# A perceiver layer: the first value chunk is loaded ahead of the last context chunk

### What does this kernel compute?

```python
x = x + matmul(fake_quant(layernorm(x)), fake_quant(ctx_4096))      # 8-bit grid, per batch
x = x + attention(layernorm(x))     # qkv = h @ attn_qkvw + b, 32 heads of 64, softmax, @ attn_ow + ob
x = x + ffn(layernorm(x))           # h @ W_base.T + b_base + top-2 of 8 rank-16 adapters
```

### What does the change do?

The last context pair is taken out of SyncE's loop. Between its two chunks the four pieces of value chunk 0 are loaded, into a buffer of their own that lies where `w_lo` is (the low part is formed in place); the first piece of q goes between the second and third piece of the last context chunk, the rest of q behind it. The buffers are laid out anew: `ctx_raw` now lies over `raw` and `attT_hi`/`attT_lo`, and q's high part goes to `q0_hi`, over the attention's output tensors, so that the value chunk stays in `w_hi`/`w_lo` for batch 1. TensorE does all of batch 0's value products, with the last context chunk and q's high products of batch 0 between and behind them, then the transpositions of batch 1, then the value products of batch 1 and the rest of q. The value sums go to banks 6 and 7.

```diff
+        with nc.sbuf_tensor("ctx_raw", [P, CTX_SLOTS, PIECE], fp32) as ctx_raw:
+            pass
+        raw = sb("raw", [P, PIECES, PIECE])
+        with nc.sbuf_tensor("q0_hi", [P, PIECES, PIECE], f32r) as q0_hi:
+            pass
         attT_hi = sb("attT_hi", [P, KT, B * T], f32r)
         attT_lo = sb("attT_lo", [P, KT, B * T], f32r)
-        raw = sb("raw", [P, PIECES, PIECE])
...
-        with nc.sbuf_tensor("ctx_raw", [P, CTX_SLOTS, PIECE], fp32) as ctx_raw:
+        w_hi = sb("w_hi", [P, PIECES, PIECE], f32r)
+        with nc.sbuf_tensor("v0_raw", [P, PIECES, PIECE], fp32) as v0_raw:
             pass
-        w_hi = sb("w_hi", [P, PIECES, PIECE], f32r)
         w_lo = sb("w_lo", [P, PIECES, PIECE], f32r)
...
-            for j in range(PIECES):
-                straight_piece(qkv_pieces, 0, j)
...
-            for c in (1, 2):
-                for i in range(PIECES):
-                    halves_piece(c, c, i)
+            last_pair = B * CH // 2 - 1
+            for slot in range(PIECES):
+                next_ctx_piece(last_pair, slot)
+            for j in range(PIECES):
+                straight_piece(qkv_pieces, 0, j, v0_raw)
+            for slot in range(PIECES, CTX_SLOTS):
+                if slot == PIECES + 2:
+                    halves_piece(1, 1, 0)
+                next_ctx_piece(last_pair, slot)
+            for i in range(1, PIECES):
+                halves_piece(1, 1, i)
+            sp.dma_start(qk_bias[:, :], qk_bias_in).then_inc(qk_bias_done, 16)
+            for i in range(PIECES):
+                halves_piece(2, 2, i)
...
 # ScalarE
-            ctx_quantise(28)
-            ctx_quantise(30)
...
-            act.wait_ge(ctx_odd, CTX_PIECES // 2 - 2)
-            split(0, 0)
-            split(0, 1)
+            for j in range(PIECES):
+                split(0, j)
+            ctx_quantise(28)
+            split(1, 0)
+            ctx_quantise(30)
+            split(1, 1)
+            split(1, 2)
             ln_root(4, 1)
-            split(0, 2)
-            split(0, 3)
+            split(1, 3)
             xT_round(4, 1)
...
 # VectorE
-            ctx_quantise(29)
             x1_update(1, 2)
-            ctx_quantise(31)
...
+            for j in range(PIECES):
+                split(0, j)
+            ctx_quantise(29)
+            ctx_quantise(31)
             x1_update(1, CH - 1)
             dve.wait_ge(x1_stats, 2 * CH)
             ln_start(4, 1)
-            split(0, 0)
             ln_finish(4, 1)
             dve.wait_ge(xn_turned, 4)
             normalise(1)
-            split(0, 1)
             xT_rest(4, 1)
-            split(0, 2)
-            split(0, 3)
...
 # TensorE
-            pe.wait_ge(x1_ready, 2 * CH - 1)
-            pe.wait_ge(xT_ready, 4)
-            for j in range(PIECES):
-                pe.wait_ge(w_hi_ready, j + 1)
-                tokens_piece(xT_hi, xT_lo, j, SET_B, (0,), closes=False, products=HIGH)
-                if j == 2:
-                    turn_xn(4, 1)
-            for j in range(PIECES):
-                piece_ready(0, j)
-                tokens_piece(xT_hi, xT_lo, j, SET_B, (0,), products=LOW)
-                if not j:
-                    pe.wait_ge(xT_ready, 8)
-                tokens_piece(xT_hi, xT_lo, j, SET_B, (1,)).then_inc(w_used, 1)
-            pe.wait_ge(x1_ready, 2 * CH)
-            features_piece(1, 0)
-            features_piece(1, 1)
-            pe.wait_ge(v_stored, B)
-            features_piece(1, 2)
-            features_piece(1, 3)
+            pe.wait_ge(xT_ready, 4)
+            v0_high(0)
+            v0_high(1)
+            v0_low(0)
+            v0_high(2)
+            v0_low(1)
+            v0_high(3)
+            v0_low(2)
+            pe.wait_ge(x1_ready, 2 * CH - 2)
+            ctx_piece(1, CH - 1, ctx_bank(CH - 1), 0)
+            ctx_piece(1, CH - 1, ctx_bank(CH - 1), 1)
+            v0_low(3)
+            pe.wait_ge(x1_ready, 2 * CH - 1)
+            q0_high(0, 0)
+            ctx_piece(1, CH - 1, ctx_bank(CH - 1), 2)
+            ctx_piece(1, CH - 1, ctx_bank(CH - 1), 3)
+            q0_high(1, 0)
+            pe.wait_ge(x1_ready, 2 * CH)
+            q0_high(2, 0)
+            turn_xn(4, 1, range(0, 2))
+            q0_high(3, 0)
+            turn_xn(4, 1, range(2, 4))
+            for j in range(PIECES):
+                pe.wait_ge(xT_ready, 4 + j + 1)
+                tokens_piece(xT_hi, xT_lo, j, SET_V0, (1,)).then_inc(w_used, 1)
+            for i in range(PIECES):
+                q0_high(i, 1)
+                piece_ready(1, i)
+                features_low(i, 0)
+                features_low(i, 1).then_inc(w_used, 1)
```

More of the change, by code:

```diff
@@ L124, in perceiver_layer @@
         SCORES, PROBST, ATT = 4, 6, 7
+        SET_V0 = 6
         x_in_done = [sem(f"x_in_done{b}") for b in range(B)]
@@ L196, in ctx_bank, with turn_bank @@
         def ctx_bank(n):
-            return SET_A if n % 2 else SET_B
+            return SET_B if n % 2 else SET_A
+        def turn_bank(k, i):
+            return 4 + (i % 2 if k == 4 else i)
         def columns(n):
@@ L217, in _, with next_ctx_piece, straight_piece @@
                 ctx_piece(1, slot)
-            sp.dma_start(qk_bias[:, :], qk_bias_in).then_inc(qk_bias_done, 16)
-            with sp.Fori(1, B * CH // 2) as pair:
+            def next_ctx_piece(pair, slot):
+                sp.wait_ge(ctx_odd if slot % 2 else ctx_even, (pair - 1) * PIECES + slot // 2 + 1)
+                ctx_piece(2 * pair + slot // PIECES, slot)
+            with sp.Fori(1, B * CH // 2 - 1) as pair:
                 for slot in range(CTX_SLOTS):
-                    sp.wait_ge(ctx_odd if slot % 2 else ctx_even, (pair - 1) * PIECES + slot // 2 + 1)
-                    ctx_piece(2 * pair + slot // PIECES, slot)
-            def straight_piece(source, c, j):
+                    next_ctx_piece(pair, slot)
+            def straight_piece(source, c, j, place=raw):
                 width = source.shape[-1] // 2
@@ L229, in straight_piece @@
                     part = slice(h * width, (h + 1) * width)
-                    sp.dma_start(raw[:, j, part], source[c, j, :, part]).then_inc(weights_in[j], 16)
+                    sp.dma_start(place[:, j, part], source[c, j, :, part]).then_inc(weights_in[j], 16)
             def weight_piece(source, c, w, j):
@@ L235, in weight_piece @@
                 straight_piece(source, c, j)
-            for j in range(PIECES):
-                straight_piece(qkv_pieces, 0, j)
             def halves_piece(c, w, i):
                 pair, half = i // 2, i % 2
-                sp.wait_ge(w_ready, (w - 1) * PIECES + i + 1)
+                if isinstance(w, int) and w == 1:
+                    sp.wait_ge(ctx_odd if i % 2 else ctx_even, (B * CH // 2 - 1) * PIECES + i // 2 + 1)
+                    sp.wait_ge(w_hi_ready, i + 1)
+                else:
+                    sp.wait_ge(w_ready, (w - 1) * PIECES + i + 1)
                 for h in range(2):
@@ L291, in _ @@
             pool.wait_ge(ctx_used, CTX_PIECES)
-            pool.wait_ge(w_hi_ready, PIECES)
+            pool.wait_ge(w_hi_ready, 2 * PIECES)
             pool.dma_start(rows[:, 0, :], v_bias_in.partition_broadcast(P)).then_inc(row_in[0], 16)
@@ L363, in xT_round @@
                     act.activation(xT_hi[:, 4 * i:4 * i + 4, b * T:(b + 1) * T],
-                                   ps[:, 4 + i, :].rearrange("p (k t) -> p k t", k=4), ACT.Copy)\
+                                   ps[:, turn_bank(k, i), :].rearrange("p (k t) -> p k t", k=4), ACT.Copy)\
                        .then_inc(xT_hi_ready, 1)
@@ L402, in split @@
                     act.wait_ge(w_used, used)
-                if width == PIECE:
+                if isinstance(w, int) and w == 0:
+                    dst, src = w_hi[:, j, :], v0_raw[:, j, :]
+                elif isinstance(w, int) and w == 1:
+                    act.wait_ge(ctx_odd if j % 2 else ctx_even, CTX_PIECES // 2 - PIECES // 2 + j // 2 + 1)
+                    dst, src = q0_hi[:, j, :], raw[:, j, :]
+                elif width == PIECE:
                     dst, src = w_hi[:, j, :], raw[:, j, :]
@@ L447, in att_round @@
                    .then_inc(att_hi_ready, 1)
-            act.wait_ge(ctx_odd, CTX_PIECES // 2 - 2)
-            split(0, 0)
-            split(0, 1)
+            for j in range(PIECES):
[5 more added lines that the diff above has]
+            split(1, 2)
             ln_root(4, 1)
-            split(0, 2)
-            split(0, 3)
+            split(1, 3)
             xT_round(4, 1)
-            for j in range(PIECES):
-                split_next(0, j)
             act.wait_ge(qk_bias_done, 16)
[L462 to L469, removed]
+            split(2, 0, 1)
+            split(2, 1, 2)
+            store_part(0, 0, 1, 0, (xn_turned, 8))
+            split(2, 2, 3)
+            store_part(0, 0, 1, 1)
+            split(2, 3, 4)
+            split_next(2, 0)
+            split_next(2, 1)
+            store_part(1, 0, 2, 0)
+            split_next(2, 2)
```

(74 more changed lines are left out.)

### Where does the old version spend its time?

How to read it: one execution, slowest core, us unless ns; L and a number is a source line. 1 busy time by engine, 2 the same in 40 slices (tenths; PEclk the granted TensorE clock), 3 DMA queues, 4 the chain that set the end, 5 groups by cost and what they waited for, 6 DMA issues and landing times.

```text
span 587.3 us, 7743 instructions
## 1 busy us (share of the span) xinstructions
PE 550.8 (94%) x2938; PEld 441.0 (75%) x2938; DVE 337.1 (57%) x426; ACT 269.4 (46%) x331; POOL 40.1 (7%) x32
## 2 busy tenths in 40 slices
PE   0698787999999999999999999999999999999997
PEld 0243344888888888888888888888888888987885
DVE  4485667755766444664447644476095586587420
ACT  2695456434465343653435534345153263542310
POOL 5000000002500000000000000000000000019000
PEclk9999999999999999999999999999999999999999
DMA  8999998996664455544555445574259411967310
GB/s 330 421 420 422 422 419 345 321 343 207 211 216 148 151 195 177 193 144 159 189 179 187 143 166 191 176 252 144 73 184 311 149 39 42 319 251 249 110 37 36
DMA packets 55704, 127.30 MB, mean 217 GB/s; under 512 B 3712, under 2 KB 37504, under 8 KB 50816
## 3 DMA queue, kind: packets, MB, share of 16 engines
q1 hardware_dynamic: 55104, 122.78, 58.9%
q0 software_dynamic: 576, 4.19, 1.8%
HBM read 124.86 MB, written 2.10 MB: 216 GB/s over the span
## 4 chain that ended last, share of the span: by engine, by line
PE 84%; DMA 12%; DVE 2%; SPq 1%; ACT 1%; issue 0%; ACTq 0%; DVEq 0%
PE ps L989 44%; PE ps L1009 20%; PE ps L1019 10%; DMA ctx_raw<-ctx_pieces 8%; DMA raw<-qkv_pieces 4%; PE ps L934 2%; PE ps L1080 1%; PE ps L1103 1%; PE ps L1090 1%; PE ps L1195 1%; DVE rows L616 1%; PE ps L948 1%; PE ps L1209 1%; SPq L230 1%; SPq L211 0%
## 5 line engine op out<-in xcount | busy, mean ns | idle before, releaser
L706 DVE TENSOR_TENSOR w_lo<-raw,w_hi 128x2048 fp32r<-128x2048 f32 x80 | 190.1, 2384 | 121.4 <-ACT w_hi L408 121.2
L408 ACT ACTIVATE w_hi<-raw 128x2048 fp32r<-128x2048 f32 (+1 forms) x84 | 155.8, 1859 | 188.9 <-PE ps L989 118.4
L989 PE MATMUL ps<-w_hi,xT 128*128 128x512 f32 x512 | 158.8, 391 | 2.4 <-ACT w_hi L408 2.1
L1009 PE MATMUL ps<-xT,w_hi 128*128 128x512 f32 x512 | 124.0, 394 | 0.0
L989 PEld LDWEIGHTS ps<-w_hi,xT 128*128 128x128 f32 x512 | 95.8, 188 | 23.7 <-issue 1.8
L1009 PEld LDWEIGHTS ps<-xT,w_hi 128*128 128x128 f32 x512 | 93.9, 188 | 19.8 <-issue 0.5
L989 PE MATMUL ps<-w_lo,xT 128*128 128x512 f32 x256 | 97.7, 389 | 0.0
L1019 PEld LDWEIGHTS ps<-xT,w_lo 128*128 128x128 f32 x512 | 65.6, 191 | 2.5
L1019 PE MATMUL ps<-xT,w_lo 128*128 128x256 f32 x512 | 66.4, 283 | 0.0
L934 PE MATMUL ps<-rows,soft 128*128 128x512 f16 x128 | 50.2, 392 | 10.2 <-ACT rows L351 8.3
L989 PEld LDWEIGHTS ps<-w_lo,xT 128*128 128x128 f32 x256 | 48.1, 188 | 9.8
(11 more groups left out here) (109 smaller groups left out, 373.9 us busy)
## 6 DMA issues: line engine op xcount, KB each, us to landing
raw<-qkv_pieces SPq DMA_DIRECT2D x96, 512.0 KB, 4.9
ctx_raw<-ctx_pieces SPq DMA_DIRECT2D x32, 1024.0 KB, 17.6
raw<-ow_pieces SPq DMA_DIRECT2D x32, 512.0 KB, 4.6
raw<-base_pieces SPq DMA_DIRECT2D x32, 512.0 KB, 5.3
x<-x_in SPq DMA_DIRECT2D x2, 1024.0 KB, 10.3
out<-x SPq DMA_DIRECT2D x8, 256.0 KB, 4.3
raw<-aw_pieces SPq DMA_DIRECT2D x8, 136.0 KB, 2.1
rows<-v_bias_in POOLq DMA_DIRECT2D x1, 1024.0 KB, 6.2
```

Source lines behind the costliest of these rows:

```text
L408: act.activation(dst, src, ACT.Copy).then_inc(w_hi_ready, 1)
L706: dve.tensor_tensor(dst, src, hi, ALU.subtract).then_inc(w_ready, 1)
L989: ins = pe.matmul(ps[:, first_bank + b, :], a[:, kt, tok], w[:, j, cols], start=kt == 0 and n == 0, stop=closes and kt == KT - 1 and n == ...
L1009: pe.matmul(ps[:, (SET_B if pair else SET_A) + t, :], w_hi[:, i, cols], xT[:, kt, :, :].rearrange("p a n -> p (a n)"), start=kt == 0, stop ...
```

### What were the times without the change?

| | before |
|---|---|
| time, median of 3 runs | 588.66 us (588.61 to 589.21) |
| time of the profiled execution | 589.12 us |
| its span | 587.3 us |
| TensorE matmul busy | 550.8 us (94%) |
| VectorE busy | 337.1 us (57%) |
| ScalarE busy | 269.4 us (46%) |
| chain that ended last | TensorE 84%, DMA 12%, VectorE 2% |
| DMA engines' queue of weights, context and tokens | 122.78 MB, 58.9% of 16 engines' span |

### What was predicted before the run?

Memory bounds the kernel to about 100 us, TensorE from 103.5. Batch 1's transpositions and last q pass, ending at 116.2 to 118.1 us against break-even 114.1, come 2 to 4 us late: 591.2 us, range 588.8 to 593.2.

### What happened to the run time?

The edit hardly moved the run time (+0.32%).

| | before | after |
|---|---|---|
| time, median (lowest to highest) | 588.63 us (588.45 to 589.21), 6 runs | 590.56 us (590.34 to 590.97), 6 runs |
| ratio after to before | | 1.0032, 95% interval 1.0022 to 1.0043 |
| span of the profiled execution | 587.3 us | 588.8 us |
| TensorE matmul busy, matmuls | 550.8 us, 2938 | 552.9 us, 3002 |

The change makes the kernel 1.9 us slower. The 64 further matmuls are the second passes of q's high part (4 pieces, 16 each). Of the 2.1 us by which TensorE is busier, 1.5 lie between 52 and 75 us (19.12 against 17.64), where in this execution the granted clock was 0.93 on average and in that of the kernel before 1.00; the context comes no later for it, so these 1.5 us cost nothing.

What follows compares the result with a forecast made beforehand.

Steps and rivals of the forecast that it cites:

- That the kernel gets slower because batch 1 is late: Whole kernel: batch 1's last transposition ends 2 to 4 us past break-even; 591.2 us, chance 0.67 of slower.
- break-even point: TensorE, batch 1's last transposition: must end by 103.5 + 10.6 = 114.1 us for the change to cost nothing.
- When the pieces land: DMA loads: value pieces from 82.8 us, context at about 92.8 to 102.8, q's four at 97.8 to 110.3.
- The slow estimate of a q piece: DMA load of q: each piece may take 3.1 us, putting the last as late as 112.8 us.
- When batch 1 is transposed: After the third q split (109.7 to 111.6 us) and queued root: transpositions and last q pass end at 116.2 to 118.1.
- The added passes: q's high part on TensorE: two 256-column passes, 2 × 1.91 us, replace one of 3.65; 0.7 us over four pieces.
- The way to the other side: Normalisation hides behind q passes, value work mostly fills the idle 3.6 us: 587.0 us; chance 0.18 of over 0.2% faster.

### Why was the prediction right, and where a term was off?

**The main cause.** The loads come one behind another, each 1 MB piece taking about 2.5 us or more. Putting the value chunk and one q piece ahead of pieces of the last context chunk lets TensorE work earlier, but delays the last context piece by 13 us (103.26 against 90.23) and with it batch 1's tokens, and TensorE then waits for q pieces as they land. Between 75 and 103.5 us TensorE idles 2.2 us less than before (3.57 against 5.75), after that 2.8 us more, so 0.6 us more in all. Its waits from 84 us up to k go from 3.9 to 4.5 us, of which 3.0 are for q, where before there were none. On top come 0.8 us of matmul time, since q's high part is multiplied in two passes of 256 columns in place of one of 512. These two make 1.4 of the 1.5 us by which k, the next chunk of weights, begins later in the traces; behind it the kernels are alike. The medians differ by 1.9, since the profiled execution of the kernel before took 0.5 us more than its median. With the order of the work put back and q's high part whole again, all new buffers kept, the time was 588.73 us beside 588.77 for the kernel before: the loss was gone. With q's pieces read in rows of 4 KB in place of 1 KB (and so from the wrong columns), which makes them land at the rate of the others, it was 588.98: most of the loss was gone with the order and the passes still in place.

**That the kernel gets slower because batch 1 is late: right.** The forecast was 591.2 us, slower by 2.5; measured were 590.56, slower by 1.9. The reason forecast, that TensorE's last transposition of batch 1 comes too late for the work done ahead of it, is what the trace shows. That the number came so close is in part luck, as the break-even point below shows.

**When the pieces land: right.** The forecast put q's four pieces at 97.8, 105.3, 107.8 and 110.3 us, the last as late as 112.8 if q's pieces move at the 332 GB/s of the stretch in which q and k pieces flow. ScalarE took them at 98.3, 106.2, 109.4 and 112.1. The slow estimate of a q piece was 3.1 us (a piece of 1,048,576 bytes at 332 GB/s gives 3.16); it is 2.9 (98.26 − 95.38 behind a context piece, later 2.90, 3.20 and 2.76). This small term makes most of the loss: reading q in long rows took 1.6 us off the time, leaving a ratio to the kernel before of 1.0005 (0.9996 to 1.0014), which can't be told from no change.

**When batch 1 is transposed: right.** The forecast had the third q piece's split end at 109.7 to 111.6, the root queued behind it, and the transpositions and the last q pass end at 116.2 to 118.1. The split ended at 111.3, the root ran at 111.2 to 111.4, the transpositions began at 113.7 and ended, with batch 1's value products right behind them, at 117.6. The place of the root has a price that the forecast took as given: its argument was ready at 109.35, and it waited 1.8 us behind the split of the third q piece. No run puts the root ahead of that split, so what this would win back stays open.

**The break-even point: mis-sized, and the failed step of the sum.** The forecast held that the last transposition must end by 114.1 us, counting 16 low products of the value chunk (3.65 us) and half of q's high part (7.0 us) as the work that the kernel before still had to do at 103.5 and the kernel after does ahead of that transposition. At 114.1 the two kernels would thus come out level. It left out eight high products. The chain of the kernel before shows them:

```profile
99.85 2.12 PE ps L989 x8
101.97 1.75 PE ps L948 x16
103.72 16.36 PE ps L989 x72
```

Behind the transpositions stand 72 products, not 64: 8 high ones of the fourth value piece, 16 low ones of batch 0 and 48 of batch 1. Eight at 16.36 / 72 = 0.227 us are 1.8 us, and the 72 begin at 103.72, not 103.5. In the kernel after, 48 products (10.92 us) and q without half of its high part (6.89 us less) are left, so break-even lay at 103.72 + 16.36 − 10.92 + 6.89 = 116.05, and 117.58 is 1.53 us late instead of 2 to 4. The start of k, 1.53 us later, agrees. With the right point the forecast's own landing times, 116.2 to 118.1, would have given 0.2 to 2.1 us late, about 589.8 us by its middle. The forecast of 591.2 came closer because this error, the middle of its landing times, which lay some 0.4 us early, and its choice of 2.5 us out of 2 to 4 partly made up for each other.

**The added passes, forecast at 0.7 us: right.** In the kernel before, with q's high part in two passes as its only change, they cost 0.9 us (ratio 1.0013, 1.0004 to 1.0022); its trace shows 23.03 us for q's stretch against 22.24.

**The way to the other side, at 587.0 us: one condition held, the other failed.** It needed batch 1's normalisation to hide behind the q passes, and that it did: it ran from 112.29 to 113.64, while TensorE did the third q pass from 111.41 to about 113.6. But it also needed the idle 3.6 us between 75 and 93.4 us to be mostly filled, and only 0.8 of them were (3.62 against 2.79); and the q passes themselves waited for their data, 0.33, 1.56 and 1.11 us.

### What carries over to other kernels?

Where a kernel's front is bound by memory, a load brought forward delays every load behind it by its full time (here five pieces of about 2.5 us put the last context piece 13 us later); so ask not only which wait it fills, but which stage gates the rest and when that stage's last byte now lands. To compare two orders, list everything still to be done at the point from which the engine no longer waits, product by product: one group of eight left out was 1.8 of the 1.95 us by which this forecast's break-even point was off. Ahead of that point, the layout of a load counts too: q's pieces were read in short rows in the kernel before too, where TensorE never waited for them; once it did, reading them in long rows was worth 1.6 us.

### What did the runs show of the hardware?

**Short rows.** A 1 MB piece read in rows of 1 KB took 2.9 us on average (2.88, 2.90, 3.20, 2.76); with the same pieces read in rows of 4 KB, and nothing else changed, the last two took 2.54 us each on average (105.40 to 110.48). The Trainium skill, page "DMA: Bandwidth & Descriptors", section "Specifications", gives 512 B and more as enough for line rate; here 1 KB was not, and the measurement decides.

**The clock after idle time.** With q's early passes taken out, in the one run of it, TensorE idled 3.0 us before 103.1 and 5.4 us before 113.8, and the granted clock was 0.52 in 104.0 to 107.2 and 0.51 in 113.7 to 121.3, the lower of its two levels, 1.2 GHz. After the shorter idle time it fell only once TensorE was at work again: four matmuls from 103.08 on still followed each other at the higher rate. At the lower level the matmuls of 512 columns followed each other every 0.43 us:

```profile
104.60 0.63 PE L977 MATMUL ps<-rows,soft 128*128 128x512 f16 x1
105.03 0.63 PE L977 MATMUL ps<-rows,ones_h 128*128 128x512 f16 x1
...
107.57 0.38 PE L977 MATMUL ps<-rows,ones_h 128*128 128x512 f16 x1
107.79 0.38 PE L977 MATMUL ps<-rows,soft 128*128 128x512 f16 x1
```

At the higher level it is 0.22 us. The Trainium skill, page "TensorE: Matmul & The Clock Gate", section "What's actually happening", names these two levels and says that idle time brings the lower one; this trace agrees. The traces also show that idle time of one length does not always bring it: TensorE waited 2.14 us just before 55.5 us in the kernel after and before 55.9 in the kernel before, and the clock then granted from 56.8 to 59.8 was 0.50 in the first and 1.00 in the second. In the run without the early passes the lower clock made the batch 1 value products 1.4 us longer (12.32 against 10.92). That is part of the 3.7 us by which this run's loss passed what I had expected; most of the rest is that the transpositions ended at 118.3, where I had expected 116.4.
